# One GpSimd queue, gathers and scatters: all gathers first, and one base sum moved behind two additions on VectorE

## The chip, the cores and the metric

The kernel runs on one NeuronCore of a Trainium2 chip. The metric is device time of one execution in microseconds (us); lower is better. TensorE, VectorE, ScalarE and GpSimd are called by these names in the text; the profile calls them PE (PEld for its weight loads), DVE, ACT and POOL. SP is SyncE, which here only issues DMAs. "q" behind an engine's name is its instruction queue (waits, branches, register work, DMA issues).

## What is computed

The reference is one layer of an "audio tower" on 64 x 16 = 1024 tokens of width 128, all in float32:

```python
W = weight * mask[None, :, :]                       # (16, 5000, 128)
h = jnp.einsum('bg,egp->bep', x, W) + bias          # (64, 16, 128)
h = h + attn(layernorm(h))                          # squared cosine scores, softmax over 16 tokens
t = layernorm(h).reshape(1024, 128)
shared = sum over 2 experts of gelu(t @ sw1.T + sb1) @ sw2.T + sb2
probs = softmax(t @ gate_w.T + gate_b)              # 8 routed experts
top_v, top_i = top_k(probs, 2)
routed = sum over the 2 chosen experts of top_v * (gelu(t @ rw1.T + rb1) @ rw2.T + rb2)
out = h + shared + routed
```

An expert has a hidden width of 512, so its two matrices have 128 x 512 elements each. Every token goes to two of the eight routed experts: 2048 token-expert pairs.

## The kernel before, in words

The program is written engine by engine, with semaphores between them; nothing reorders it. Each engine's list is the order of its work, and an instruction that waits holds up everything behind it on its engine.

**Stage 1 (0 to about 113 us).** SP streams 39 chunks of x, mask and weights (1120 KB each) and a short rest into a ring of six buffers, VectorE multiplies each chunk by the mask, and TensorE accumulates h. **Stage 2 (to about 134 us)** is the two layer norms and the attention. **Stage 3** is the mixture of experts, in which the change lies.

*Routing.* TensorE computes the router's logits, VectorE picks two experts per token and sorts the 2048 pairs by expert into 16 blocks of 128 pairs (`BLOCKS` = 16). A block can hold pairs of two experts, so the experts are run over `NB` = 23 *runs*, each one block with one expert's weights. `src` (row of each pair's token in `t_dram`) and `dst` (row of `y_dram` for each result) are computed on VectorE, in `sources()` and `destinations()`.

*Gathers.* GpSimd issues an indirect DMA per block, `gather(b)` (L431), which fetches the 128 token rows of block b (128 x 512 bytes) from `t_dram` into `t_rows[:, b]` and raises `gathered[b]`.

*TensorE's order.* For every block b `t_block(b)` (L1079) waits for `gathered[b]` and transposes the rows; VectorE keeps them in `tb_all` (`t_block_keep`, L828) and copies the block of the next run to `tb` (`run_copy`, L835). For every run b `block_up(b)` (L1089) multiplies by the first matrix, after waiting for its weights `w` and for `tb_copied`; ScalarE applies gelu (L550); `block_down(b)` (L1100) multiplies by the second matrix; and `block_out(b)` on VectorE (L842) adds the bias into `y_rows[:, b]` and raises `y_ready`. From run 2 on TensorE's list is, in each turn b:

```python
            for b in range(2, NB):
                if b + 3 < BLOCKS:
                    t_block(b + 3)
                if b + 1 < NB:
                    block_up(b + 1)
                block_down(b)
```

so the transposition of block 15 stands in turn 12, ahead of `block_up(13)`. After turn 22 comes the last part of the shared experts (`up(LAST)` L1021, `down(LAST)` L1029).

*Weights of the runs.* SP loads `w` for each run (L356, 578 KB each) into a ring of eight (`WRING`). Loads 2 to 7 also wait for `gathered[b - 2]`, later ones for `y_ready` of the run eight places before.

*Scatters.* `scatter(b)` (L438) on GpSimd waits for `y_ready` to reach b + 1 and sends `y_rows[:, b]` to its rows of `y_dram`. All 23 have source buffers of their own, so no compute waits for a scatter before the end. GpSimd's list before: gathers 0 to 8 (`AHEAD` = 9), then `dst_ready`, then for every b `gather(b + 9)` while there are any, and `scatter(b)`. Gather 9 so stands ahead of scatter 0, and gathers 10 to 15 each behind a scatter that has a wait.

*Registers.* VectorE reads which block each run uses into registers in four portions, `read_runs` (L867), in the turns before the block loop and at turns 0, 6 and 12 (`READ_TURN`).

*The end.* `y_dram` has two rows per token, the lower and the higher. After scatters 0 to 21 SP and ScalarE's queue load the lower rows (`load_lower`, L302, two halves), and after scatter 22 the higher rows in four pieces (`load_higher`, L307; `OUT_PIECES` names their tiles: pieces 0 and 2 are the first half of the tokens and are on SP, pieces 1 and 3 the second half and on ScalarE's queue). VectorE builds `base` = shared + residual: of the first half at L890, plus the weighted lower rows (L893); of the second half at L897 after `down_done` reaches 4, which is the end of `down(LAST)`. It adds the weighted higher rows of pieces 0 and 2 (L902, four instructions). For pieces 1 and 3 TensorE forms the weighted sums of both rows (L1161, `base_done`), and VectorE adds them to `base` (L909). Each piece is stored as it is ready (`store_piece`, L314): 0 and 2 on SP, 1 and 3 on ScalarE's queue.

Of the kernel before, what the change touches and what calls it, by code (L numbers as in the profile page):

```python
# [8 lines left out]
ALU = mybir.AluOpType  # L9
# [30 lines left out]
BLOCKS = PAIRS // P  # L40
# [2 lines left out]
B2 = 2 * FF  # L43
B1 = B2 + P
WE = B1 + FB
AHEAD = 9
LAST = NS * 2 - 1
LAST_BANKS = (2, 1, 3, 0)
TURN_BANKS, OUT_BANKS, SUM_BANKS = (7, 2), (6, 3), (7, 6)
# [12 lines left out]
def build(nc, tiles, rest, shared, routed, shared_b1, shared_b2, gate_w, gate_b, out):  # L62
    ctx = ExitStack()
    with ctx:
        def sem(name):
            return ctx.enter_context(nc.semaphore(name))
# [5 lines left out]
        def place(name, shape, dtype, at):  # L72
            bytes_ = 2 if dtype == BF16 else 4
            for n in shape[1:]:
                bytes_ *= n
            assert at + bytes_ <= size, (name, at, bytes_, size)
            return nc.alloc_sbuf_tensor_at(name, shape, dtype, offset=origin + at)
# [9 lines left out]
        base = place("base", [P, TILES, P], F32, 86016)  # L87
# [7 lines left out]
        h2 = place("h2", [P, TILES, P], F32, 122912)  # L95
# [96 lines left out]
        banks = [psum[:, n, :] for n in range(8)]  # L192
# [55 lines left out]
        down_done = sem("down_done")  # L248
# [27 lines left out]
        tiled = lambda a: a.rearrange("p (t d) -> p t d", d=P)  # L276
        HT = (slice(0, TILES // 2), slice(TILES // 2, TILES))
# [92 lines left out]
        def _(eng):  # L370
# [11 lines left out]
                              base=0, pattern=[[-1, P]], channel_multiplier=1)  # L382

            eng.affine_select(out=lower[:, :], in_=lower[:, :], compare_op=ALU.is_ge, fill=0.0,
                              base=-1, pattern=[[1, P]], channel_multiplier=-1)
            eng.affine_select(out=tri[:, :, :], in_=tri[:, :, :], compare_op=ALU.is_ge, fill=0.0,
                              base=-1, pattern=[[1, NR], [-1, NR]], channel_multiplier=0)
# [42 lines left out]
            def gather(b):  # L430
                eng.indirect_dma_start(  # L431
                    out=t_rows[:, b, :], out_offset=None, in_=t_dram[:, :],
                    in_offset=bass.IndirectOffsetOnAxis(ap=src[:, b:b + 1].bitcast(U32), axis=0),
                    bounds_check=last_token, oob_is_err=False).then_inc(gathered[b], 16)

            def scatter(b):
                eng.wait_ge(y_ready, b + 1)
                eng.indirect_dma_start(  # L438
                    out=y_dram[:, :], out_offset=bass.IndirectOffsetOnAxis(ap=dst[:, b:b + 1].bitcast(U32), axis=0),
                    in_=y_rows[:, b, :], in_offset=None,  # L440
                    bounds_check=last_row, oob_is_err=False)\
                   .then_inc(scattered if b < NB - 1 else last_scattered, 16)
# [1 line left out]
            for q in range(2):  # L444
                eng.wait_ge(t_stored[q], 16)
            eng.wait_ge(src_ready, 1)
            for b in range(AHEAD):
                gather(b)
            eng.wait_ge(dst_ready, 1)
            for b in range(NB):  # L450
                if b + AHEAD < BLOCKS:
                    gather(b + AHEAD)
                scatter(b)


# [133 lines left out]
        def _(eng):  # L589
            links = [0]  # L590

            def mark(ins):

                links[0] += 1
                ins.then_inc(dve_link, 1)
                return links[0]

            def link(ins):

                eng.wait_ge(dve_link, mark(ins))  # L600
# [292 lines left out]
                s = eng.scalar_tensor_tensor(out=base[:, t, :], in0=y_in[:, t, :], scalar=cw_pair[:, 0, t:t + 1],  # L893
                                             in1=base[:, t, :], op0=ALU.mult, op1=ALU.add)
            link(s)
            eng.wait_ge(down_done, 4)
            link(eng.tensor_tensor(base[:, HT[1], :], tiled(banks[5][:, :]), h2[:, HT[1], :], ALU.add))  # L897
            for n in (0, 2):
                t0, t1 = OUT_PIECES[n]
                eng.wait_ge(y_loaded[n], 16)  # L900
                for t in range(t0, t1):
                    s = eng.scalar_tensor_tensor(out=out_sb[:, t, :], in0=y_in[:, TILES + t, :],  # L902
                                                 scalar=cw_pair[:, 1, t:t + 1], in1=base[:, t, :],
                                                 op0=ALU.mult, op1=ALU.add)
                s.then_inc(piece_ready[n], 1)
            for i, n in enumerate((1, 3)):
                t0, t1 = OUT_PIECES[n]
                eng.wait_ge(base_done, i + 1)
                eng.tensor_tensor(out_sb[:, t0:t1, :], tiled(banks[SUM_BANKS[i]][:, 0:(t1 - t0) * P]), base[:, t0:t1, :],  # L909
                                  ALU.add).then_inc(piece_ready[n], 1)  # L910
# [3 lines left out]
        def _(eng):  # L914
# [21 lines left out]
            for n, (r, _, c0, c1) in enumerate(TAIL_MASKS):  # L936
                eng.wait_ge(masked, RING * LOOPS + n + 1)
                for c in range(c0, c1):
                    mm = quarter(ring[:, r, :], P, c, False, r == TAIL - 1)
                    if r == TAIL - 1 and c % 2:  # L940

                        mm.then_inc(h_summed, 1)
                if (r, c1) == (POOL_MASK[0], POOL_MASK[2]):
                    eng.wait_ge(pool_masked, 1)
                    quarter(ring[:, r, :], P, POOL_MASK[2], False, False)
# [256 lines left out]
```

## Time and profile before

| | us |
|---|---|
| runs of the kernel before, median of 3 | 217.84 |
| lowest and highest | 217.16 and 218.1 |
| the profiled execution, its own time | 217.9 |
| its span in the trace, first to last instruction | 216.1 |
| TensorE busy | 174.4 (81%) |
| VectorE busy | 143.3 (66%) |
| ScalarE busy | 57.8 (27%) |
| GpSimd busy | 48.0 (22%) |
| DMA queue of SP (q1), share of 16 engines' span | 71.6% |

The profiled execution took 217.9 us, of which 216.1 us are the span that the trace shows; 1.8 us lie around it. Busy shares are means over stages with different limits: stage 1 is a stream of DMAs, the expert stage is near the limit of TensorE. What an edit in the expert stage is worth has to be read there.

### The profile page before, as it was taken

To read this page: it belongs to the slowest core of one execution; us is meant where nothing else is said; L and a number is where in the kernel's file an instruction comes from. 1 tells how busy PE (TensorE), PEld (TensorE's weight loads), DVE (VectorE), ACT (ScalarE), POOL (GpSimd) and SP (SyncE) were. 2 spreads that over 40 slices of the span, in tenths; PEclk is the share of its full clock that TensorE was granted. 3 is DMA by queue.
4 is the path that set the end of the run, shared out by engine and by line. 5 is a ranking of instruction groups with operands and counts; after the bars stand their busy time and mean duration, and the time that the engine had idled before them with its cause. 6 is when DMAs were issued, how large, how long until landed. Compare 5 with 4: busy or idle time off the path is not lost.

```text
span 216.1 us, 3196 instructions
## 1 busy us (share of the span) xinstructions
PE 174.4 (81%) x1061; PEld 103.0 (48%) x1061; DVE 143.3 (66%) x248; ACT 57.8 (27%) x150; POOL 48.0 (22%) x73
## 2 busy tenths in 40 slices
PE   0199977777777777777888988999999997999993
PEld 0023211111111111111227785587999986999673
DVE  0699888888888888888995888895217342232224
ACT  2000000000000000000005876585245764666430
POOL 7000000000000000000020120006757777575500
PEclk9999999999999999999999999999999999999999
DMA  6999999999999999999993002004799999972153
GB/s 222 358 420 425 423 421 425 421 425 425 425 425 421 423 425 420 423 425 420 405 341 113 0 2 97 3 0 135 236 314 388 400 360 338 367 239 78 36 196 107
DMA packets 13886, 64.42 MB, mean 298 GB/s; under 512 B 2361, under 2 KB 4025, under 8 KB 9129
## 3 DMA queue, kind: packets, MB, share of 16 engines
q1 hardware_dynamic: 11650, 60.93, 71.6%
q0 software_dynamic: 1248, 2.56, 3.5%
q10 hardware_dynamic: 976, 0.79, 1.1%
q8 instruction: 6, 0.10, 0.2%
q14 instruction: 6, 0.05, 0.1%
HBM read 61.71 MB, written 2.56 MB: 297 GB/s over the span
## 4 chain that ended last, share of the span: by engine, by line
PE 43%; DMA 36%; DVE 11%; DVEq 2%; ACT 2%; issue 2%; POOL 1%; SPq 0%; POOLq 0%; ACTq 0%
DMA ring<-tiles_dram 30%; PE psum L918 10%; DVE ring L288 8%; PE psum L1089 7%; PE psum L1021 7%; PE psum L1029 6%; PE psum L1100 6%; DMA rest_tile<-rest_dram 3%; DMA t_rows<-t_dram,src 3%; DVEq L867 2%; PE psum L958 2%; PE psum L952 2%; PE psum L983 1%; DVE rest_tile L288 1%; PE psum L1041 1%
## 5 line engine op out<-in xcount | busy, mean ns | idle before, releaser
L288 DVE TENSOR_TENSOR ring<-ring 128x2048 f32<-128x2048 f32 (+2 forms) x44 | 89.7, 2058 | 13.1 <-DMA ring<-tiles_dram 13.0
L918 PE MATMUL psum<-ring 128*64 128x512 f32 x312 | 77.0, 617 | 23.2 <-DVE ring L288 23.0
L918 PEld LDWEIGHTS psum<-ring 128*64 128x64 f32 x312 | 20.0, 139 | 80.9 <-DVE ring L288 54.5
L550 ACT ACTIVATE g<-psum,w 128x128 f32<-128x128 f32 x92 | 26.3, 368 | 24.0 <-PE psum L1089 24.0
L462 ACT ACTIVATE h_rows<-psum 128x512 f32<-128x512 f32 x1 | 0.6, 597 | 111.4 <-PE psum L918 111.4
L438 POOL DMA_INDIRECT y_dram<-y_rows,dst x23 | 22.7, 989 | 13.5 <-DVE y_rows L842 9.5
L1089 PE MATMUL psum<-tb,w 128*128 128x128 f32 x184 | 24.6, 277 | 0.4 <-DVE tb L835 0.2
L1100 PE MATMUL psum<-w,g 128*128 128x128 f32 x184 | 24.4, 275 | 0.5 <-ACT g L550 0.5
L288 POOL TENSOR_TENSOR ring<-ring 128x512 f32<-128x512 f32 x1 | 1.7, 1721 | 102.9 <-DMA ring<-tiles_dram 102.9
L1089 PEld LDWEIGHTS psum<-tb,w 128*128 128x128 f32 x184 | 22.3, 192 | 1.1 <-issue 0.7
L1100 PEld LDWEIGHTS psum<-w,g 128*128 128x128 f32 x184 | 22.4, 192 | 0.7 <-DVE y_rows L842 0.7
L431 POOL DMA_INDIRECT t_rows<-t_dram,src x16 | 16.9, 1054 | 24.5 <-DVE src L789 19.9
L842 DVE TENSOR_TENSOR y_rows<-psum,w 128x128 f32<-128x128 f32 x23 | 6.6, 288 | 19.6 <-PE psum L1100 19.6
L1029 PEld LDWEIGHTS psum<-sw,act 128*128 128x128 f32 x128 | 15.2, 192 | 1.8 <-issue 1.4
L1029 PE MATMUL psum<-sw,act 128*128 128x128 f32 x128 | 15.9, 276 | 0.2 <-ACT act L559 0.2
L1021 PE MATMUL psum<-t_cols,sw 128*128 128x512 f32 x32 | 15.2, 603 | 0.0
L918 PE MATMUL psum<-rest_tile 9*64 9x512 f32 x8 | 3.7, 1069 | 9.9 <-DVE rest_tile L288 9.9
L828 DVE COPY tb_all<-psum 128x128 f32<-128x128 f32 x16 | 4.6, 286 | 10.0 <-PE psum L1079 7.0
L835 DVE TENSOR_REDUCE tb<-tb_all 128x128 f32 (+1 forms) x23 | 6.5, 283 | 5.9 <-PE psum L1089 3.4
L534 ACT ACTIVATE act<-psum,shared_b 128x512 f32<-128x512 f32 x12 | 8.2, 686 | 4.9 <-PE psum L1021 4.9
L958 PE MATMUL psum<-ident 128*128 128x128 f32 x60 | 7.7, 275 | 0.0
L1021 PEld LDWEIGHTS psum<-t_cols,sw 128*128 128x128 f32 x32 | 5.5, 190 | 4.3 <-issue 4.3
(154 smaller groups left out, 115.9 us busy)
## 6 DMA issues: line engine op xcount, KB each, us to landing
ring<-tiles_dram SPq DMA_DIRECT2D x37, 1120.0 KB, 11.8
w<-routed_dram SPq DMA_DIRECT2D x23, 578.0 KB, 6.1
sw<-shared_dram SPq DMA_DIRECT2D x2, 512.0 KB, 12.1
ring<-tiles_dram SPq DMA_DIRECT2D x3, 256.0 KB, 10.7
ring<-tiles_dram SPq DMA_DIRECT2D x1, 608.0 KB, 10.7
ring<-tiles_dram SPq DMA_DIRECT2D x1, 512.0 KB, 11.6
t_dram<-h_rows SPq DMA_DIRECT2D x2, 256.0 KB, 2.0
y_dram<-y_rows,dst POOLq DMA_INDIRECT x23, 3.6
```

What stands on the lines that cost most here:

```text
L288: return eng.tensor_tensor(w, w, m, ALU.mult)
L431: eng.indirect_dma_start(out=t_rows[:, b, :], out_offset=None, in_=t_dram[:, :], in_offset=bass.IndirectOffsetOnAxis(ap=src[:, b:b + 1].bi ...
L438: eng.indirect_dma_start(out=y_dram[:, :], out_offset=bass.IndirectOffsetOnAxis(ap=dst[:, b:b + 1].bitcast(U32), axis=0), in_=y_rows[:, b, ...
L534: eng.activation(act[:, k % 2, fb * HALF:(fb + 1) * HALF], banks[fb][:, :], ACT.Gelu, bias=shared_b[:, c:c + 1]).then_inc(gelu_done, 1)
L550: n = eng.activation(g[:, b % 2, cols], banks[b % 2][:, cols], ACT.Gelu, bias=w[:, b % WRING, B1 + fb:B1 + fb + 1])
L842: eng.tensor_tensor(y_rows[:, b, :], banks[OUT_BANKS[b % 2]][:, 0:P], w[:, b % WRING, B2:B1], ALU.add)\
L918: return eng.matmul(banks[n // 2][el * B:(el + 1) * B, :], tile[0:parts, P:W0], tile[0:parts, c:c + 512], start=start, stop=stop)
L958: eng.matmul(banks[bank][:, 0:P], ident[:, :], ident[:, :], start=True, stop=True)
L1021: eng.matmul(bank[:, :], sw[:, x, fb * P:(fb + 1) * P], t_cols[:, cols], start=True, stop=True)\
L1029: mm = eng.matmul(banks[4 + q][:, n * P:(n + 1) * P], act[:, q, fb * HALF + n * P:fb * HALF + (n + 1) * P], sw[:, x, FF + fb * P:FF + (fb ...
L1089: mm = eng.matmul(banks[b % 2][:, fb * P:(fb + 1) * P], w[:, b % WRING, fb * P:(fb + 1) * P], tb[:, b % TRING, :], start=True, stop=True)
L1100: mm = eng.matmul(banks[OUT_BANKS[b % 2]][:, 0:P], g[:, b % 2, fb * P:(fb + 1) * P], w[:, b % WRING, FF + fb * P:FF + (fb + 1) * P], start ...
```

## The change

GpSimd now issues all 16 gathers, then waits for `dst_ready`, then issues the 23 scatters, each after its own `y_ready`. `AHEAD` goes. On VectorE the second half's base sum (with its wait for `down_done` = 4 and the link behind it) moves from ahead of the four additions of pieces 0 and 2 to behind them. No instruction is added or removed otherwise, and no size changes.

```diff
-AHEAD = 9
...
             eng.wait_ge(src_ready, 1)
-            for b in range(AHEAD):
+            for b in range(BLOCKS):
                 gather(b)
             eng.wait_ge(dst_ready, 1)
             for b in range(NB):
-                if b + AHEAD < BLOCKS:
-                    gather(b + AHEAD)
                 scatter(b)
...
             link(s)
-            eng.wait_ge(down_done, 4)
-            link(eng.tensor_tensor(base[:, HT[1], :], tiled(banks[5][:, :]), h2[:, HT[1], :], ALU.add))
             for n in (0, 2):
                 t0, t1 = OUT_PIECES[n]
                 eng.wait_ge(y_loaded[n], 16)
...
                 s.then_inc(piece_ready[n], 1)
+            eng.wait_ge(down_done, 4)
+            link(eng.tensor_tensor(base[:, HT[1], :], tiled(banks[5][:, :]), h2[:, HT[1], :], ALU.add))
             for i, n in enumerate((1, 3)):
                 t0, t1 = OUT_PIECES[n]
                 eng.wait_ge(base_done, i + 1)
```

GpSimd's list around the expert stage, before (a gather is `t_rows<-t_dram,src`, a scatter `y_dram<-y_rows,dst`):

```order
L431 DMA t_rows<-t_dram,src 128x128 [waits src_ready,t_stored1,t_stored0]
L431 DMA t_rows<-t_dram,src 128x128 x8
L431 DMA t_rows<-t_dram,src 128x128 [waits dst_ready]
L438 DMA y_dram<-y_rows,dst 5120x128 [waits y_ready]
L431 DMA t_rows<-t_dram,src 128x128
L438 DMA y_dram<-y_rows,dst 5120x128 [waits y_ready]
L431 DMA t_rows<-t_dram,src 128x128
```

It goes on so, scatter and gather in turn, to the sixteenth gather, and ends in 17 scatters. The same list of the changed kernel (its lines are numbered one lower):

```order
L430 DMA t_rows<-t_dram,src 128x128 [waits src_ready,t_stored1,t_stored0]
L430 DMA t_rows<-t_dram,src 128x128 x15
L437 DMA y_dram<-y_rows,dst 5120x128 [waits y_ready,dst_ready]
L437 DMA y_dram<-y_rows,dst 5120x128 [waits y_ready] x22
```

Gathers 10 to 15 no longer stand behind scatters 0 to 5; scatter 0 stands behind six gathers more.

VectorE's list at the end of the program, before:

```order
L893 SCALAR_TENSOR_TENSOR base<-y_in,cw_pair,base 128x128 x3
L897 TENSOR_TENSOR base<-psum,h_61 128x512 [waits down_done,dve_link]
L902 SCALAR_TENSOR_TENSOR out_sb<-y_in,cw_pair,base 128x128 [waits y_loaded0,dve_link]
L902 SCALAR_TENSOR_TENSOR out_sb<-y_in,cw_pair,base 128x128
L902 SCALAR_TENSOR_TENSOR out_sb<-y_in,cw_pair,base 128x128 [waits y_loaded2]
L902 SCALAR_TENSOR_TENSOR out_sb<-y_in,cw_pair,base 128x128
L909 TENSOR_TENSOR out_sb<-psum,base 128x256 [waits base_done] x2
```

and in the changed kernel, where L897 is the addition and L902 the base sum:

```order
L890 SCALAR_TENSOR_TENSOR base<-y_in,cw_pair,base 128x128 x3
L897 SCALAR_TENSOR_TENSOR out_sb<-y_in,cw_pair,base 128x128 [waits y_loaded0,dve_link]
L897 SCALAR_TENSOR_TENSOR out_sb<-y_in,cw_pair,base 128x128
L897 SCALAR_TENSOR_TENSOR out_sb<-y_in,cw_pair,base 128x128 [waits y_loaded2]
L897 SCALAR_TENSOR_TENSOR out_sb<-y_in,cw_pair,base 128x128
L902 TENSOR_TENSOR base<-psum,h_61 128x512 [waits down_done]
L906 TENSOR_TENSOR out_sb<-psum,base 128x256 [waits base_done,dve_link]
L906 TENSOR_TENSOR out_sb<-psum,base 128x256 [waits base_done]
```

The base sum stands now behind the waits for `y_loaded[0]` and `y_loaded[2]`.

## Rows read from the trace of the kernel before

**Rows 1.** The page: DMA busy tenths in 40 equal slices of the span.

```profile
DMA  6999999999999999999993002004799999972153
```

**Rows 2.** Who waited for whom from 165 to 190 us: total, times, longest.

```profile
PE psum L1079 <- DMA t_rows<-t_dram,src: 1.5, 1, 1.5
...
PE psum L1089 <- DVE tb L835: 0.2, 1, 0.2
```

**Rows 3.** TensorE's timeline: start, us, engine, line, operation [idle before it <-releaser].

```profile
176.62 1.06 PE L1100 MATMUL psum<-w,g 128*128 128x128 f32 x8
177.62 0.33 PE L1079 MATMUL psum<-ident,t_rows 128*128 128x128 f32 x1
177.79 1.06 PE L1089 MATMUL psum<-tb,w 128*128 128x128 f32 x8
178.69 1.06 PE L1100 MATMUL psum<-w,g 128*128 128x128 f32 x8
...
179.69 1.06 PE L1089 MATMUL psum<-tb,w 128*128 128x128 f32 x8
...
183.18 0.33 PE L1079 MATMUL psum<-ident,t_rows 128*128 128x128 f32 x1 [1.53 <-DMA t_rows<-t_dram,src]
183.34 1.06 PE L1089 MATMUL psum<-tb,w 128*128 128x128 f32 x8
```

**Rows 4.** The chain of waits from 176 to 190 us: start, us, what.

```profile
177.17 5.96 DMA t_rows<-t_dram,src
```

**Rows 5.** GpSimd's timeline, gathers L431 and scatters L438.

```profile
147.35 1.61 POOL L431 DMA_INDIRECT t_rows<-t_dram,src  x1 [19.95 <-DVE src L789]
...
159.75 1.00 POOL L431 DMA_INDIRECT t_rows<-t_dram,src  x1 [0.30 <-issue]
162.54 1.02 POOL L438 DMA_INDIRECT y_dram<-y_rows,dst  x1 [1.79 <-DVE y_rows L842]
163.86 1.04 POOL L431 DMA_INDIRECT t_rows<-t_dram,src  x1 [0.30 <-issue]
...
177.17 1.03 POOL L431 DMA_INDIRECT t_rows<-t_dram,src  x1 [0.30 <-issue]
...
189.42 0.98 POOL L438 DMA_INDIRECT y_dram<-y_rows,dst  x1 [2.19 <-DVE y_rows L842]
...
204.06 0.97 POOL L438 DMA_INDIRECT y_dram<-y_rows,dst  x1 [0.65 <-DVE y_rows L842]
```

**Rows 6.** Line L431 from 147.3 to 160.7 us: the first ten gathers.

```profile
DMA to landing us min/median/max: 3.6/4.9/6.1
```

**Rows 7.** Line L431 from 163.8 to 172 us: gathers 10 to 13.

```profile
DMA to landing us min/median/max: 5.4/5.8/7.0
```

**Rows 8.** DMA queues from 152 to 165 us: packets, MB, share of 16 engines.

```profile
q1 hardware_dynamic: 864, 3.59, 81.1%
q0 software_dynamic: 256, 0.53, 13.8%
```

**Rows 9.** Line L356 at 165.6 us: the weight load of run 10.

```profile
L356 SPq DMA_DIRECT2D w<-routed_dram x1: 333/333/333, 165.7 to 165.7; - x1
DMA to landing us min/median/max: 7.0/7.0/7.0
```

**Rows 10.** VectorE's timeline at the end.

```profile
211.00 0.69 DVE L897 TENSOR_TENSOR base<-psum,h 128x512 f32<-128x512 f32 x1 [2.28 <-PE psum L1029]
211.73 1.14 DVE L902 SCALAR_TENSOR_TENSOR out_sb<-y_in,cw_pair,base 128x128 f32<-128x128 f32 x4
212.78 0.74 DVE L909 TENSOR_TENSOR out_sb<-psum,base 128x256 f32<-128x256 f32 x2
```

**Rows 11.** Line L307 on SP at 208.1 us: the load of piece 2.

```profile
L307 SPq DMA_DIRECT2D y_in<-y_dram x1: 434/434/434, 208.0 to 208.0; - x1
DMA to landing us min/median/max: 3.6/3.6/3.6
```

**Rows 12.** ScalarE's queue at the end: the stores of pieces 1 and 3.

```profile
213.23 0.97 ACTq L314 DMA_DIRECT2D out_dram<-out_sb  x2
```

## The prediction, made before the changed kernel had run

> **What bounds the kernel now.** I read the page's slices first. The DMA engines are full up to 113 us, where neither edit reaches, and full again from about 157 to 189 us [rows 1]: this is the expert stage, in which SP streams the weights of 23 runs. What matters there is what TensorE waits for, so the waits from 165 to 190 us come next [rows 2]. There is one long wait of matmuls, 1.5 us of a transposition (L1079) for a gather; what `block_up` (L1089) waits for VectorE is 0.2 us. Everything else in that stretch is TensorE's own work. TensorE's timeline places it [rows 3]: turn follows turn at 179.69 - 177.79 = 1.90 us, but `block_up(13)` starts 183.34 - 179.69 = 3.65 us after its predecessor. The delay is 1.75 us, and the transposition of block 15 just ahead of it begins at 183.18, 0.05 us after a gather landed at 177.17 + 5.96 = 183.13 [rows 4]. That is gather 15. Block 13's transposition at 177.62 was a little late too: from the start of `block_down(9)` at 176.62 to that of `block_up(11)` at 177.79 it is 1.17 us, and in the next turn, without a wait, 179.69 - 178.69 = 1.00 us. I put these 0.17 us down to gather 13, which went out 5.3 us ahead of gather 15.
>
> Why was gather 15 late? GpSimd's timeline [rows 5] answers. The first ten gathers run one after another, from 147.35 (1.61 us long) to 159.75; from the second on one comes every 1.00 + 0.30 = about 1.3 us. Then scatter 0 waits 1.79 us for VectorE's `y_rows`, and from there scatters and gathers take turns: gather 10 at 163.86, gather 15 at 177.17, so (177.17 - 163.86) / 5 = 2.66 us from gather to gather, while TensorE takes a block in 1.90 us. The ten-gather lead is used up, and the last gather arrives late. GpSimd is not short of time afterwards: at 189.42 scatter 13 has waited 2.19 us for its data.
>
> **Edit 1, the gathers first.** Nothing is added; six gathers move past six scatters and scatters 0 to 5 move behind them.
> *Gathers.* With 1.31 us from one to the next, gather 10 is issued at 159.75 + 1.31 = 161.1 and gather 15 at 159.75 + 6 x 1.31 = 167.6 us, 9.6 us ahead of now. The first ten took 3.6 to 6.1 us to land [rows 6], gathers 10 to 13 took 5.4 to 7.0 [rows 7]; with 7.0 the last lands at 174.6. Block 15's transposition is due at 183.18 - 1.70 = 181.5 (181.3 once gather 13's loss is gone). So 6.7 us are in hand, and both losses go: -1.75 - 0.17 = **-1.92 us**. The wait is on TensorE's path, and no other engine stands in its way at that turn: what TensorE would wait for next are weights and VectorE's copies.
> *VectorE's register reads* (L867) hold `run_copy` up at turns 6 and 12; the 0.2 us that `block_up` waited for VectorE [rows 2] is of this kind. They depend on TensorE's own outputs, so they shift with it: 0 gained, 0 lost.
> *Weights.* In 13 us SP's queue had 864 packets at 81.1% and GpSimd's queue 256 packets at 13.8% [rows 8]. An indirect DMA of 64 KB is 32 packets, so 13.8% x 13 us x 32 / 256 = 0.22 us of all 16 engines. From 161.1 to 168.9 us the changed kernel issues six gathers; before there were two gathers and three scatters in that stretch. The net load is one transfer, 0.22 us; if all six went wholly ahead of the weights it would be 1.3 us. The load for run 10, issued at 165.7, landed after 7.0 us at 172.7 [rows 9], 3.0 us before `block_up(10)` began at about 175.7, the smallest margin of the loads issued after 161 us. Bounds 0 and +1.3 us on a landing, both under 3.0: cost 0. The gates of the loads for runs 2 to 7 are gathers 0 to 5, which do not move.
> *Scatters.* Scatter 0 goes out at 168.9 instead of 162.54. At 1.31 us each, scatter 12 is out at 168.9 + 12 x 1.31 = 184.6 us and done 1 us later. Scatter 13's data will be there at 189.42 - 1.92 = 187.5, so GpSimd has caught up by then, and the last scatter goes 0.6 us after its predecessor ends, as now. All `y_rows` have a place of their own, so nobody waits for a scatter in between. Cost 0, as long as the rate holds; that is the cover.
>
> **Edit 2, the base sum later.** I keep the old times here; edit 1 shifts the whole end. Before, VectorE is idle until 211.00, then runs base sum (0.69), four additions (1.14, about 0.26 from start to start) and the two last sums from 212.78 to 213.52 [rows 10]; ScalarE's queue stores pieces 1 and 3 from 213.23 on [rows 12], which is the end of the program. In the new order the additions of piece 2 must wait for its rows: issued at 208.04, they landed after 3.6 us, at 211.7 [rows 11]. So: piece 0's two additions are done in the idle time, piece 2's start at 211.72, the base sum at 211.72 + 2 x 0.26 = 212.24, it ends at 212.94, and the last two sums begin at 212.98 against 212.78. The critical stores come **0.20 us later**; those of pieces 0 and 2 earlier, which nobody needs. Bounds: with piece 2 landed by 211.0 all four additions would be out of the way and the last pair 0.3 us earlier (less is not possible, since `base_done` comes then); with a landing 0.3 us later it is +0.5. I take +0.20, the trace's own landing.
>
> **Sum.** -1.92 + 0.20 = -1.72 us. The profiled execution has 217.9 us (span 216.1 and 1.8 around it), so 216.2; it stands 0.06 above the median of 217.84, from which the forecast is 217.84 - 1.72 = **216.1 us**, -0.8%. A measurement of this kernel tells about 0.5% from no change, 1.1 us, so the line is at 216.75.
>
> **Rivals.**
> *A. Another wait takes part of it back.* The DMA engines are 94.9% busy with the two queues from 152 to 165 us [rows 8] and stay full. If the burst stretched the weight load of run 10 to more than 7.0 + 3.0 = 10 us, TensorE would stall one turn earlier instead. For it: that load takes 7.0 us already, beside full engines; against it: the 0.22 us above. A load of 11 us costs 1.0: 217.1 us. The Trainium skill, "DMA: Bandwidth & Descriptors", section on queues, rings and completion order, says that each DMA engine takes turns between its queue rows packet by packet, so a burst of gathers would compete one to one with the weights; the profile's longer landings under load agree in kind.
> *B. The end costs more.* Piece 2 lands 0.6 us later than in the trace: +0.8 instead of +0.2, 216.7 to 216.9.
> *C. The wait for gather 15 is not in the ordinary execution.* If it landed as fast as the fastest gather, 3.6 us [rows 6], it would be there at 180.8, ahead of its due time; edit 1 would then bring nothing and edit 2 its +0.2: 218.0 us. Against it: 5.96 us under full engines, and and gathers 10 to 13 took at least 5.4. In the same page of the Trainium skill, the section on the anatomy of one DMA gives 2.0 us and bytes over 436 GB/s, as an estimate 2.15 us for 64 KB; by it gather 15 would be in time and the change worthless. The trace disagrees, 3.6 to 7.0 us.
> *D. Slower: the scatters' backlog reaches the end.* The last scatter must go at 204.06 - 1.92 = 202.1 us. From 168.9 it has 33.2 us for 22 steps, 1.51 us each. If a scatter step in the backlog took longer than that, the last one would be late, and from 1.59 us a step the gain is gone. The first gather took 1.61 + 0.30 = 1.91 us; at that rate the last scatter goes at 210.9, 8.8 us late, and the time is about 225. Against it: all following steps take 1.31 us, beside full DMA engines too.
>
> **Chances.** Forecast 0.64, with 215.4 to 216.7 as its own range (the stall term from 1.3 to 2.3, as a gather lands 0.6 us sooner or later, and the bounds of the end). A 0.21 and B 0.07, both within 0.5%; C 0.03, the same; D 0.05, slower. Faster is 0.64, same 0.31, slower 0.05. The range goes up to 217.6 to take in A and B, and leaves out C and D and a little at the lower end: 215.4 to 217.6.
>
> **What would show it.** Right: 16 gathers about 1.3 us apart, the last at 167.6; no idle time before L1079 from a DMA; turns of 1.90 us through block 15; scatters without a pause from 168.9 to about 185 us, in step with `y_rows` afterwards; TensorE's last part 1.9 us earlier; VectorE's last two sums finished 0.2 us further behind the end of `down(LAST)` than before, with an idle piece before the third addition. Wrong: a wait of L1089 for `w`, gathers that take over 12 us to land, a last scatter that waits for its engine and not for `y_rows`, or a span shorter by less than 1.1 us.

## The result and the profile after

| | us |
|---|---|
| kernel before, median of 6 runs | 217.74 (217.16 to 218.1) |
| changed kernel, median of 6 runs | 216.03 (215.63 to 216.3) |
| ratio | 0.992, 95% interval 0.9906 to 0.9934 |
| profiled execution of the changed kernel | 216.09, span 214.3 |

The change makes the kernel 1.7 us faster, between 1.4 and 2.0 by the interval. The forecast was 216.1 us. All line numbers from here on are those of the changed kernel where one of its rows is shown: gathers L430, scatters L437, transpositions L1076, `block_up` L1086, `block_down` L1097, the base sum L902, the additions of pieces 0 and 2 L897, the last two sums L906.

GpSimd's timeline, to be read against [rows 5]:

```profile
147.19 1.61 POOL L430 DMA_INDIRECT t_rows<-t_dram,src  x1 [19.95 <-DVE src L786]
...
167.44 1.01 POOL L430 DMA_INDIRECT t_rows<-t_dram,src  x1 [0.30 <-issue]
168.75 1.03 POOL L437 DMA_INDIRECT y_dram<-y_rows,dst  x1 [0.30 <-issue]
...
184.18 0.97 POOL L437 DMA_INDIRECT y_dram<-y_rows,dst  x1 [0.30 <-issue]
187.42 0.97 POOL L437 DMA_INDIRECT y_dram<-y_rows,dst  x1 [2.26 <-DVE y_rows L839]
...
202.06 0.97 POOL L437 DMA_INDIRECT y_dram<-y_rows,dst  x1 [0.64 <-DVE y_rows L839]
```

Gather 15 goes out at 167.44 in place of 177.17, scatter 0 at 168.75 in place of 162.54. Thirteen scatters follow one another without a pause, the fourteenth waits 2.26 us for its rows (2.19 before), and the last waits for VectorE as before. Line L430 at 167.3 us, gather 15 alone, to be read against [rows 4] and [rows 7]:

```profile
DMA to landing us min/median/max: 6.2/6.2/6.2
```

It was there at 173.6 us, not because it landed faster (5.96 us before) but because it went out 9.7 us earlier. TensorE's timeline, to be read against [rows 3]; `block_up(10)`, L1086 at 175.48, is the first row:

```profile
175.48 1.13 PE L1086 MATMUL psum<-tb,w 128*128 128x128 f32 x8 [0.19 <-ACT g L547]
176.44 1.06 PE L1097 MATMUL psum<-w,g 128*128 128x128 f32 x8
177.34 0.27 PE L1076 MATMUL psum<-ident,t_rows 128*128 128x128 f32 x1
177.44 1.06 PE L1086 MATMUL psum<-tb,w 128*128 128x128 f32 x8
...
179.34 1.06 PE L1086 MATMUL psum<-tb,w 128*128 128x128 f32 x8
180.23 1.06 PE L1097 MATMUL psum<-w,g 128*128 128x128 f32 x8
181.13 0.27 PE L1076 MATMUL psum<-ident,t_rows 128*128 128x128 f32 x1
181.24 1.06 PE L1086 MATMUL psum<-tb,w 128*128 128x128 f32 x8
...
184.81 1.06 PE L1086 MATMUL psum<-tb,w 128*128 128x128 f32 x8
185.70 1.06 PE L1097 MATMUL psum<-w,g 128*128 128x128 f32 x8
187.09 1.13 PE L1086 MATMUL psum<-tb,w 128*128 128x128 f32 x8 [0.34 <-ACT g L547]
```

`block_up(13)` begins 181.24 - 179.34 = 1.90 us after `block_up(12)`, not 3.65. From 176.44 to 177.44 it is 1.00 us where it was 1.17. No matmul waits for a gather any more. What is left are two pauses that stood before too: `block_up(16)` starts 187.09 - 184.81 = 2.28 us after its predecessor, where a turn without a transposition takes twice 0.89, and `block_up(10)` at 175.48 is late in the same way. ScalarE is named as the releaser, but the gelu that `block_up(16)` waits for is that of run 14, which ended at 185.3. VectorE's copy for run 16 began only at 186.66 and took 0.29 us:

```profile
186.66 0.29 DVE L832 TENSOR_REDUCE tb<-tb_all 128x128 f32 x1 [3.15 <-PE psum L1086]
```

Experiment 8 tests whether this copy is the cause.

VectorE's timeline at the end, against [rows 10]:

```profile
208.54 0.61 DVE L897 SCALAR_TENSOR_TENSOR out_sb<-y_in,cw_pair,base 128x128 f32<-128x128 f32 x2 [1.88 <-DMA y_in<-y_dram]
209.73 0.61 DVE L897 SCALAR_TENSOR_TENSOR out_sb<-y_in,cw_pair,base 128x128 f32<-128x128 f32 x2 [0.57 <-DMA y_in<-y_dram]
210.26 0.68 DVE L902 TENSOR_TENSOR base<-psum,h 128x512 f32<-128x512 f32 x1
210.98 0.75 DVE L906 TENSOR_TENSOR out_sb<-psum,base 128x256 f32<-128x256 f32 x2
```

and TensorE's last rows of the shared experts and its own last sums (L1158):

```profile
205.73 3.17 PE L1026 MATMUL psum<-sw,act 128*128 128x128 f32 x26 [0.17 <-ACT act L556]
208.74 1.95 PE L1158 MATMUL psum<-y_in,diag 128*128 128x128 f32 x16
```

The shared experts end at 208.90. The base sum could start there; it starts at 210.26, behind a pause of 0.57 us for piece 2. The last two sums begin 210.98 - 208.90 = 2.08 us after the end of the shared experts, where before it was 212.78 - 210.89 = 1.89.

The two spans add up as follows. `block_up(0)` starts 0.14 us earlier in this execution (153.80 against 153.94), which is not of the change. From there to `block_up(11)` -0.21, to `block_up(13)` -1.75, to `block_up(22)` +0.11 (16.65 against 16.54 us; the pause before `block_up(16)` is 0.1 longer), to the end of the shared experts 0, to the last sums +0.19, to the end of the program -0.02: together -1.82 us, 216.08 to 214.26.

### The profile page after: what moved, and what is told of

Read it like the earlier page. It is cut to its first block, busy times and chain, and to the rows that moved or that the text cites. A ratio compares the mean times of both kernels' runs of the same rounds, so it can differ in the third digit from the quotient of the medians.

```text
span 214.3 us, 3197 instructions
## 1 busy us (share of the span) xinstructions
PE 174.4 (81%) x1061; PEld 103.1 (48%) x1061; DVE 143.2 (67%) x248; ACT 57.7 (27%) x150; POOL 47.6 (22%) x73
## 4 chain that ended last, share of the span: by engine, by line
PE 50%; DMA 34%; DVE 10%; ACT 2%; issue 1%; POOL 1%; SPq 0%; DVEq 0%; POOLq 0%; ACTq 0%
DMA ring<-tiles_dram 27%; PE psum L915 14%; PE psum L1086 10%; PE psum L1097 8%; DVE ring L287 7%; PE psum L1026 5%; PE psum L1018 5%; DMA rest_tile<-rest_dram 3%; PE psum L955 2%; DMA y_in<-y_dram 2%; DMA y_dram<-y_rows,dst 2%; PE psum L949 2%; PE psum L980 1%; ACT g L547 1%; DVE rest_tile L287 1%
## 5 line engine op out<-in xcount | busy, mean ns | idle before, releaser
L437 POOL DMA_INDIRECT y_dram<-y_rows,dst x23 | 22.5, 978 | 12.1 <-DVE y_rows L839 8.4
L1086 PE MATMUL psum<-tb,w 128*128 128x128 f32 x184 | 24.6, 277 | 0.5 <-ACT g L547 0.5
L1097 PE MATMUL psum<-w,g 128*128 128x128 f32 x184 | 24.4, 275 | 0.5 <-ACT g L547 0.5
L1086 PEld LDWEIGHTS psum<-tb,w 128*128 128x128 f32 x184 | 22.4, 192 | 1.2 <-issue 0.8
L1097 PEld LDWEIGHTS psum<-w,g 128*128 128x128 f32 x184 | 22.4, 192 | 0.7 <-DVE y_rows L839 0.7
L430 POOL DMA_INDIRECT t_rows<-t_dram,src x16 | 16.7, 1042 | 24.5 <-DVE src L786 19.9
```

The source lines that it names most:

```text
L430: eng.indirect_dma_start(out=t_rows[:, b, :], out_offset=None, in_=t_dram[:, :], in_offset=bass.IndirectOffsetOnAxis(ap=src[:, b:b + 1].bi ...
L437: eng.indirect_dma_start(out=y_dram[:, :], out_offset=bass.IndirectOffsetOnAxis(ap=dst[:, b:b + 1].bitcast(U32), axis=0), in_=y_rows[:, b, ...
L1086: mm = eng.matmul(banks[b % 2][:, fb * P:(fb + 1) * P], w[:, b % WRING, fb * P:(fb + 1) * P], tb[:, b % TRING, :], start=True, stop=True)
L1097: mm = eng.matmul(banks[OUT_BANKS[b % 2]][:, 0:P], g[:, b % 2, fb * P:(fb + 1) * P], w[:, b % WRING, FF + fb * P:FF + (fb + 1) * P], start ...
```

## The experiments

One theory stood against two rivals. **Order of issue**: gather 15 was late because six scatters stood ahead of it or its forerunners, and the base sum's new place costs a little. The rivals are **the end** (the gain comes from edit 2) and **congestion** (gathers mixed with scatters are slow to land whenever they go out). Ratios are to runs of the kernel before, taken beside each experiment.

**1. Edit 1 alone** (`gathers_only`). The base sum stays where it was; GpSimd's list is the new one. Against the changed kernel:

```diff
             link(s)
+            eng.wait_ge(down_done, 4)
+            link(eng.tensor_tensor(base[:, HT[1], :], tiled(banks[5][:, :]), h2[:, HT[1], :], ALU.add))
             for n in (0, 2):
...
-            eng.wait_ge(down_done, 4)
-            link(eng.tensor_tensor(base[:, HT[1], :], tiled(banks[5][:, :]), h2[:, HT[1], :], ALU.add))
             for i, n in enumerate((1, 3)):
```

> Edit 1 alone, the end as before. Theory (order of issue: gather 15 came late because it stood behind six scatters; the later base sum costs 0.2 us): -1.92 us of 217.74, so 215.8 us, 0.1 to 0.3 below the changed kernel's 216.03, and the last two sums 0.2 us nearer to the end of the shared experts' last part than there. Rival (the gain comes from the end of the program, the earlier additions of pieces 0 and 2): then this kernel keeps little of the gain, 217 us or more.

Measured: 215.74 us, ratio 0.9921 (0.9906 to 0.9937). The whole gain is there without edit 2; the ratio with it is 0.992, so the two kernels are not told apart. Its last sums start at 210.81, with the shared experts ending at 208.92, so 1.89 us as before the change.

**2. Edit 2 alone** (`tail_only`), the kernel before with the base sum behind the four additions.

```diff
             link(s)
-            eng.wait_ge(down_done, 4)
-            link(eng.tensor_tensor(base[:, HT[1], :], tiled(banks[5][:, :]), h2[:, HT[1], :], ALU.add))
             for n in (0, 2):
...
+            eng.wait_ge(down_done, 4)
+            link(eng.tensor_tensor(base[:, HT[1], :], tiled(banks[5][:, :]), h2[:, HT[1], :], ALU.add))
             for i, n in enumerate((1, 3)):
```

> Edit 2 alone, GpSimd's list as before. Theory: +0.2 us, 217.9 us, with VectorE idle before the additions of piece 2 and the last two sums about 0.2 us later behind the end of the last part. Rival (the end brings the gain): 216 to 216.5 us.

Measured: 217.27 us, ratio 0.9992 (0.998 to 1.0005). That is no difference that can be told, and +0.2 us (1.0009) lies outside the interval. VectorE's timeline of this kernel (its additions are L900, its base sum L905):

```profile
210.39 0.61 DVE L900 SCALAR_TENSOR_TENSOR out_sb<-y_in,cw_pair,base 128x128 f32<-128x128 f32 x2 [1.84 <-DMA y_in<-y_dram]
211.42 0.61 DVE L900 SCALAR_TENSOR_TENSOR out_sb<-y_in,cw_pair,base 128x128 f32<-128x128 f32 x2 [0.42 <-DMA y_in<-y_dram]
211.95 0.68 DVE L905 TENSOR_TENSOR base<-psum,h 128x512 f32<-128x512 f32 x1
212.67 0.75 DVE L909 TENSOR_TENSOR out_sb<-psum,base 128x256 f32<-128x256 f32 x2
```

The shared experts end at 210.95 here, so the last sums begin 1.72 us later, 0.17 less than before. The order's price is set by when piece 2 lands. In the old order the last sums come 1.89 us after the end of the shared experts, in the new one about 1.28 us after that landing (209.70 to 210.98 in the changed kernel, 211.40 to 212.67 here). The two are equal with a landing 0.61 us after the end of the shared experts; it was 0.80 in the changed kernel's profile and 0.45 here. So the sign turns on a few tenths of a DMA's landing.

**3. One gather more ahead** (`ahead10`), the kernel before with `AHEAD` = 10.

```diff
-AHEAD = 9
+AHEAD = 10
```

> The kernel before with AHEAD = 10 in place of 9: scatters and gathers still take turns, but only five gathers stand behind a scatter. Theory (order of issue): gather 15 goes out one pair, 2.66 us, sooner, at 174.5, and lands after 6.0 us at 180.5, ahead of its due time of 181.3; the whole 1.9 us are won, 215.8 us, no wait of the transposition of block 15. Rival (congestion: gathers mixed with scatters are slow to land whenever they go out, and only the unmixed burst helps): the wait stays near 1.5 us and the time near 217.7.

Measured: 215.59 us, ratio 0.9913 (0.9897 to 0.993). Scatters and gathers still take turns, and the whole gain is there. Gather 15, the last L431 in GpSimd's timeline:

```profile
172.87 1.02 POOL L438 DMA_INDIRECT y_dram<-y_rows,dst  x1 [0.31 <-issue]
174.19 1.03 POOL L431 DMA_INDIRECT t_rows<-t_dram,src  x1 [0.30 <-issue]
175.52 1.01 POOL L438 DMA_INDIRECT y_dram<-y_rows,dst  x1 [0.31 <-DVE y_rows L842]
```

It went out at 174.19, landed after 4.6 us at 178.8, and block 15's transposition started on time, at 181.01. The rival of congestion falls: mixed gathers are in time once they are issued 3 us sooner.

**4. One gather less ahead** (`ahead8`), `AHEAD` = 8.

> The kernel before with AHEAD = 8: seven gathers stand behind scatters. Theory (order of issue): gather 15 goes out 2.66 us later, at about 179.8, lands at 185.8 against a due time of 181.3, a total loss of 4.5 us to gathers in place of 1.9: +2.6 us, 220.3 us, spread over several blocks. Rival (congestion, not lead): less than 1 us more than before.

Measured: 219.62 us, ratio 1.0103 (1.0082 to 1.0123), so +2.1 us where +2.6 was expected. TensorE's timeline shows the loss spread over the blocks:

```profile
172.45 0.33 PE L1079 MATMUL psum<-ident,t_rows 128*128 128x128 f32 x1 [1.18 <-DMA t_rows<-t_dram,src]
...
177.31 0.33 PE L1079 MATMUL psum<-ident,t_rows 128*128 128x128 f32 x1 [0.56 <-DMA t_rows<-t_dram,src]
...
182.09 0.33 PE L1079 MATMUL psum<-ident,t_rows 128*128 128x128 f32 x1 [0.76 <-DMA t_rows<-t_dram,src]
...
184.63 0.33 PE L1079 MATMUL psum<-ident,t_rows 128*128 128x128 f32 x1 [0.41 <-DMA t_rows<-t_dram,src]
```

Gather 15 was issued at 179.41 (expected: 179.8) and landed after 5.2 us in place of the assumed 6.0, at 184.6. That is 1.2 us sooner than expected and 1.5 us later than in the profile before, and the two spans differ by the same 1.5 us (217.6 against 216.1). The medians differ by 2.1, so this one landing overexplains the missing 0.5 us; what it is in the other executions is not shown. With 8, 9 and 10 gathers ahead the times are 219.62, 217.54 (the before runs beside them) and 215.59: one step of a scatter and gather pair, 2.66 us, costs or gives about 2 us until the lateness is gone, and nothing after (`gathers_only` is no better than `ahead10`).

**5 and 6. How far the scatters can be put off** (`idle3`, `idle8`). The changed kernel, with 3 or 8 more gathers into rows that nobody reads, between gather 15 and scatter 0; SP waits for them at the very end.

```diff
             for b in range(BLOCKS):
                 gather(b)
+            for n in range(3):
+                eng.indirect_dma_start(
+                    out=idle_rows[:, n, :], out_offset=None, in_=t_dram[:, :],
+                    in_offset=bass.IndirectOffsetOnAxis(ap=src[:, n:n + 1].bitcast(U32), axis=0),
+                    bounds_check=last_token, oob_is_err=False).then_inc(idle_landed, 16)
             eng.wait_ge(dst_ready, 1)
```

> The changed kernel with 3 more gathers, into rows that nobody reads, between gather 15 and scatter 0. They delay scatter 0 by 3 x 1.31 = 3.9 us, to 172.7. Theory (the scatters' delay is covered by the slack that the block loop leaves: a scatter step of 1.28 us against 1.79 to 1.90 us a turn): scatter 22 could go at 172.7 + 22 x 1.28 = 200.8, its rows are ready only at 202.0, so no loss: 216.0 us. Rival (each delay of the scatters comes out at the end, the change has paid for its six moved scatters too): +1 us or more, 217 us.

> The same with 8 more gathers: scatter 0 at 168.75 + 8 x 1.31 = 179.2, scatter 22 at 179.2 + 22 x 1.28 = 207.4, 5.3 us after its rows. Theory (cover that ends): +5.3 us, 221.3 us, every scatter 1.28 us behind its predecessor and none waiting for VectorE. Rival (scatters hidden however late): 216 us; rival (every delay counts): 226 us.

Measured: 215.65 us with three (ratio 0.99, 0.9862 to 0.9937) and 221.08 with eight (1.0149, 1.011 to 1.0187). Against the changed kernel's 216.03 the eight cost 5.05 us where 5.3 were expected; the three cost nothing. GpSimd's timeline, with eight, first and last scatters:

```profile
179.23 1.03 POOL L440 DMA_INDIRECT y_dram<-y_rows,dst  x1 [0.30 <-issue]
180.56 0.99 POOL L440 DMA_INDIRECT y_dram<-y_rows,dst  x1 [0.30 <-issue]
...
207.52 0.98 POOL L440 DMA_INDIRECT y_dram<-y_rows,dst  x1 [0.30 <-issue]
```

No scatter waits for VectorE any more: the queue itself is the chain, at (207.52 - 179.23) / 22 = 1.29 us a step. The cover that the prediction named is real and has an end. The last scatter goes 207.52 - 202.06 = 5.46 us later than in the changed kernel, where eight DMAs of 1.31 us each are 10.5; the other 5.0 us, about four DMAs, are covered.

That the time rose by nearly the same, 5.05 us, is not the queue alone. The last scatter landed after 2.3 us and not 3.6, so the higher rows were asked for only 4.2 us later (209.82 against 205.63). On the other side TensorE ran no matmul from 208.85 to 212.71, and its granted clock was 0.50 (1.2 GHz) from 213 to 215 us, where it had been 1.00 up to 212; its last sums took 3.38 us in place of 1.95:

```profile
212.71 3.38 PE L1166 MATMUL psum<-y_in,diag 128*128 128x128 f32 x16 [3.86 <-issue]
```

The two spans differ by 4.7 us.

That three were a little faster than none was not foreseen. In its profile the last scatter landed after 2.6 us and not 3.6; see the last section.

**7. Piece 0 ahead of the base sum, piece 2 behind it** (`split`), on the changed kernel.

```diff
-            for n in (0, 2):
+            def higher(n):
...
+            higher(0)
             eng.wait_ge(down_done, 4)
             link(eng.tensor_tensor(base[:, HT[1], :], tiled(banks[5][:, :]), h2[:, HT[1], :], ALU.add))
+            higher(2)
```

> The changed kernel with the base sum between the additions of piece 0 and those of piece 2. Theory (only piece 2's late rows made the new order costly): piece 0 in the idle time, base sum at 209.0 as soon as the last part has ended, piece 2 from 209.7, last two sums at about 210.3 and 210.75 (after TensorE's last sums) in place of 210.98 and 211.32: -0.5 us against the changed kernel, 215.5 us, and -0.4 against edit 1 alone. Rival (the end is bound by TensorE's sums or the stores): 215.7 to 216.0.

Measured: 215.71 us, ratio 0.9896 (0.9866 to 0.9926): 0.3 below the changed kernel and not told apart from it or from edit 1 alone. In VectorE's timeline piece 0's additions began only at 209.08, after a landing at 209.0 where it had been 208.4 in the changed kernel (3.3 against 2.8 us for the same load), so they held up the base sum (209.62) instead of going ahead of it. The theory of piece 2 alone was too simple: any load's landing can be the late one.

**8. Register portions of three** (`reads_spread`), on edit 1 alone.

```diff
-READS = (5, 11, 17, NB)
-READ_TURN = (0, 6, 12)
+READS = (5, 8, 11, 14, 17, 20, NB)
+READ_TURN = (0, 3, 6, 9, 12, 15)
```

> Edit 1 alone (gathers first, the end as before), and VectorE reads the runs' registers in portions of three (turns 0, 3, 6, 9, 12, 15) in place of six (turns 0, 6, 12). Theory (the two remaining pauses of the block loop, about 0.5 us each before block_up of runs 10 and 16, come from portions of six that take about 3.0 us, longer than the lead of the copies): a portion of three takes about 2 us, both pauses go, -0.9 us against edit 1 alone: 214.8 us. Rival (the pauses are ScalarE's, as the trace names it, or the first register of each portion costs most of the 3 us): 215.7 us or more.

Measured: 214.78 us, ratio 0.9862 (0.9832 to 0.9891), 0.96 us below edit 1 alone by the medians and 1.3 by the ratios, whose intervals do not meet. TensorE's `block_up` of runs 9 to 11 and 15 to 16:

```profile
173.34 1.06 PE L1086 MATMUL psum<-tb,w 128*128 128x128 f32 x8
...
175.24 1.06 PE L1086 MATMUL psum<-tb,w 128*128 128x128 f32 x8
...
177.13 1.06 PE L1086 MATMUL psum<-tb,w 128*128 128x128 f32 x8
...
184.50 1.06 PE L1086 MATMUL psum<-tb,w 128*128 128x128 f32 x8
...
186.28 1.06 PE L1086 MATMUL psum<-tb,w 128*128 128x128 f32 x8
```

Turns of 1.90 and 1.78 us, without a pause. So the pauses were VectorE's: while it reads six registers, `run_copy` waits. In the profile of `gathers_only` they were 0.47 us before `block_up(10)` (175.40 - 173.03 against 1.90) and 0.60 before `block_up(16)` (187.12 - 184.73 against 1.79). From `block_up(0)` to `block_up(22)` that kernel took 44.33 us and this one 43.00. Line L864 in this kernel and then in `gathers_only`, the load of a portion (ns, min/median/max):

```profile
L864 DVEq TENSOR_LOAD <-b_at x7: 755/776/1231, 147.9 to 188.3; - x7
```

```profile
L864 DVEq TENSOR_LOAD <-b_at x4: 1216/1435/1649, 147.5 to 183.2; - x4
```

The first portion of both kernels has four registers (1.23 and 1.22 us). A portion of three loads in 0.76 to 0.88 us, one of six in 1.42 to 1.65; each register then costs about 0.27 us more, of which 0.18 to 0.19 is work. This version beats the kernel before and the changed one.

**9 to 11. The last scatter's landing.** Three kernels ask why it takes 3.6 us. `late_lower` is the changed kernel in which SP waits for the last scatter before it loads the lower rows; `idle1` has one idle gather; `spread_late` has `late_lower`'s edit and the portions of three, with the new end.

```diff
             eng.wait_ge(scattered, 16 * (NB - 1))
-            load_lower(eng, 0)
             eng.wait_ge(last_scattered, 16)
+            load_lower(eng, 0)
```

> The changed kernel in which SP issues its load of the lower rows (256 KB) only after the last scatter has landed; before, it is issued 0.6 us after that scatter. In the kernels with 39 indirect DMAs the last scatter lands after 3.4 to 3.6 us, and its packets begin 2.4 to 2.5 us after its issue where those of its forerunners begin after 1.55. Theory A (the load gets ahead of the scatter's packets): landing after 2.3 to 2.6 us, so the higher rows come 0.9 to 1.2 us sooner and the end costs less: -0.4 to -0.6 us against the changed kernel, about 215.5. Theory B (something about the 39th DMA itself): 3.5 us again, the lower rows now 3 us late, no gain or a loss, 216.0 to 217.

> The changed kernel with 1 gather into rows that nobody reads ahead of scatter 0, so 40 indirect DMAs. With three of them the last scatter landed after 2.6 us in place of 3.6. Theory A (a race between the scatter's packets and the load of lower rows, lost by chance or by small shifts): 3.5 us, as the times around the last scatter do not change; 216.0 us. Theory B (the place of the DMA in the order: the 39th is slow and the 40th not): 2.6 us, and 0.4 us less, 215.6.

> The changed kernel with register portions of three and SP's load of the lower rows after the last scatter: the version that the runs so far point to. Theory A for the scatter: pauses of the block loop gone (-0.9) and the end 0.5 shorter: 216.0 - 1.4 = 214.6 us, at most 0.2 below the portions of three alone (214.8 with the old end). If B holds for the scatter: 215 us or more.

Measured: `late_lower` 216.01 us (0.9928, 0.99 to 0.9956), `idle1` 215.41 (0.9902, 0.9865 to 0.994), `spread_late` 214.91 (0.9873, 0.9837 to 0.9908). The last scatter of each, in the view of its line, `late_lower` and then `idle1`:

```profile
DMA to landing us min/median/max: 2.2/2.2/2.2
```

```profile
DMA to landing us min/median/max: 2.6/2.6/2.6
```

Without SP's load beside it, the landing is 2.2 us, as theory A has it (2.3 to 2.6); but with that load, issued at the same distance as in the changed kernel (202.71 after 202.06), and one DMA more in GpSimd's list, it is 2.6, as theory B has it. Neither theory is enough alone. And `late_lower`'s runs, 215.48 to 216.41, give no gain, though its profiled execution is the fastest of them: six loads now go out together, and the lower rows come at 207.33 in place of 205.43. `spread_late` adds nothing to `reads_spread`.

## Why the prediction was right

The sum was -1.72 us and the medians give -1.71. The mechanism held, as below; that the two agree to 0.01 us is luck. By its ratio edit 1 alone gave -1.7 us (-1.4 to -2.0) where -1.92 was forecast, inside the interval but not its middle, and edit 2 alone -0.2 (-0.4 to +0.1) where +0.20 was forecast.

*The wait on gather 15.* Forecast -1.75, in the two profiles -1.75 exactly, and shown by experiments 1, 3 and 4 to be a matter of when the gather is issued. *Gather 13.* Forecast -0.17; the 1.17 us went to 1.00. Experiment 3, which only moves gathers, has it too (176.33 to 177.33). *Gather 15's issue and landing.* Forecast 167.6 and 174.6 at the latest; 167.44 and 173.6. *Weights.* Forecast: no wait. The load for run 10 took 5.8 us against 7.0 [rows 9], so the burst did not slow it; no load took over 7.2 us, where the longest before took 7.9. *Scatters.* Forecast: scatter 12 at 184.6, scatter 13 on its rows at 187.5; 184.18 and 187.42. Rival D needed a step of over 1.51 us; it was 1.28 to 1.29. Experiments 5 and 6 show the slack and its end.

*The base sum.* Forecast +0.20, in the changed kernel's profile +0.19. Right there, but not as a constant: the runs of edit 2 alone exclude +0.2, and its profile shows -0.17. Both lie inside the bounds of -0.3 and +0.5; the point in them was one execution's landing. Edit 2 is worth nothing that these runs can tell.

*The register reads.* The prediction said 0 gained and lost, which held to 0.1 us, but it read their price as 0.2 us, the idle time of the matmuls in the waits. Measured start to start, the pauses before the change were 0.48 us at `block_up(10)` and 0.38 at `block_up(16)`. With edit 1 alone they were 0.47 and 0.60, and taking them away brought 0.96 by the medians.

*The rivals.* A fell by the absence of any wait for weights, B did not show, C fell with the medians of experiments 1, 3 and 4, D with the timeline. By the Trainium skill, "DMA: Bandwidth & Descriptors", the section on the anatomy of one DMA, a gather of 64 KB takes an estimated 2.15 us and would have been in time before. The trace had 5.96 us for it, and the gain of 1.7 us shows that it was late in ordinary executions too.

*The range.* Its stall term is mis-stated: 1.92 us with a landing 0.6 us sooner or later is 1.3 to 2.5, not 2.3. With both bounds of the end that gives 215.0 to 217.0 us, wider than the stated 215.4 to 216.7. The measured 216.03 lies in either.

## What to carry to other kernels

On a queue that issues in order, a transfer that others wait for should not stand behind one that waits for data nobody needs yet. Compare the step between issues (here 2.66 us) with the step of the consumer (1.90 us): the lead in front decides at which block it runs out, and one more transfer of lead was enough here. Before putting the other kind of transfer off, work out the slack at the end of the program, from the backlog's own step; here it held some four DMAs more. And price a pause by start-to-start times in the timeline, not by the idle time alone: the rows gave 0.19 us for a pause of 0.48, and 0.44 for one of 0.60.

## What was not expected of the hardware

*A load beside the last scatter.* In the profile of every kernel here with 39 indirect DMAs and SP's 256 KB load 0.6 us behind the last scatter, that scatter landed after 3.4 to 3.6 us. With the load later it was 2.2, with 40 or 42 DMAs in the list 2.6 although the load came at the same distance, and with 47, where the load came after it by 1.0 us, 2.3. The cause stays open; these are single executions of each kernel, in which the landing went with the neighbour and with the number of DMAs that went before. In the timed medians `idle1` and `idle3` are 0.6 and 0.4 us below the changed kernel, which agrees in sign, but the intervals overlap.

*Landings differ between executions by more than edit 2 was worth.* The first higher piece on SP landed after 2.8 us in the changed kernel and 3.3 in `gathers_only` and `split`, issued within 0.03 us of the same time and with the same loads around it. That alone is 0.5 us, against the 0.2 us forecast for edit 2.
